# One core, mLSTM and RWKV block: 65 columns of state per head, the second tile's values copied before its skip gate, and the first tile's output products moved behind the ffn's

## The chip, the cores and the metric

The kernel runs on one core of a Trainium2 chip. The metric is the device time of one execution in microseconds; lower is better. The engines are named TensorE (PE in profiles; PEld is its loading of stationary operands), VectorE (DVE), ScalarE (ACT), GpSimd (POOL) and SyncE (SP, which issues the DMAs).

## The reference

Input x is 16 sequences of 512 tokens of 256 features. The output is x + mLSTM(LN(x)) + FFN(LN(x)), cut here to what matters (biases are left out):

```python
xn  = layernorm(x)                                   # features of the ffn
xa  = layernorm(xn) * ln_g + ln_b                    # features of the mLSTM
x_t = xa @ W_up_l.T;  r_t = xa @ W_up_r.T
x_c = silu(conv4(x_t))                               # four taps along the features
q, k = x_c @ W_q.T, x_c @ W_k.T / 8;  v = x_t @ W_v.T      # 8 heads of 64
i, f = 15 * tanh((x_c @ [W_i, W_f].T) / 15);  o = sigmoid(x_t @ W_o.T)
# over the tokens, for each head: state c (64x64), n (64), m (scalar)
m_t = max(f + m, i);  c = exp(f - m_t + m) * c + exp(i - m_t) * v k^T;  n likewise with k
h   = o * (c q) / max(n q, 1)
out1 = ((headnorm(h) * mh_g + mh_b + x_c @ W_skip.T) * silu(r_t)) @ W_down.T
# ffn on xn: a = mu * xn + (1 - mu) * xn_previous_token
out2 = sigmoid(a_r @ W_r.T) * (square(relu(a_k @ W_k.T)) @ W_v.T)
```

## The kernel before, in words

After a preparation (weights turned, folded and split) the kernel walks over 16 sequences. `body(b)` does one sequence; 15 of them run in a loop, the last is written out once more. A sequence is two halves (`h`) of 256 tokens, a half is two tiles (`c`) of 128 tokens. In each half every engine does two tiles of the mLSTM for this half, and then the front of the next half: transposes of x, the conv, the ffn, the gates, q and k. There are 32 halves; the last has no front to prepare.

Products in full precision of f32 weights are done as three products of f32r parts, high by high, high by low and low by high (`three`, L725; `tokens`, L799). VectorE makes the low parts: `x_low`, `mix_low` (0 for the ffn's k, 1 for its r), `conv_low`, `gt_low`; ScalarE the high parts. The products inside the recurrence (scores, state products, v products, state update) are plain f32; such a product of TensorE is two instructions in the trace.

All orders are written out by hand: each engine has a list of calls, and each call waits for semaphores. Eight PSUM banks are used: four are a ring (`ring`) that products take in the order of `ring_order`, each place when its user of four uses ago is emptied; two are `sc_ps` for scores; two are `num_ps` for numerators.

The recurrence is done a tile at a time. `maxima` (L810) spreads the running maxima, ScalarE's `tile` (L1100) makes the decay matrix `dec` by exponentials, GpSimd's `mask` (L1186) makes it causal, `scores` (L820) are k times q per head, `weigh_scores` (L1467) multiplies both. `numerators` (L852) adds the state products (L860: state with the decayed q) and the v products (L868: `dec` with `v_sb`) into `num_ps`, with a 65th column per head for the denominator. `state_update` (L872) makes the new part of the state in `sc_ps`, and `update_state` (L1504) adds it. Heads come in pairs: a state tile of 128 rows holds two heads, and each product spans 130 columns (`PW`), 65 for each head. Off the diagonal `state` and the columns between heads in `v_sb` are zero, and so two heads share a product.

VectorE's list for the second tile is, in this order: biases of o and r, `x_normalise`, `skip`, `silu_r`, `q_decayed`, `k_weighted`, `weigh_scores`, `gate_skip` (L1444, skip times the gate r), `v_copy` (L1475, v into `v_sb`), `x_low`, `mix`, `divide_and_gate` (L1482: denominators, decay of the state, division, output gate L1501), `mix_low(0)` (L1340), `head_stats` (L1517). Then `gt_low(0)`, `mix_low(1)`, `conv_silu`, `conv_low`, `result(0)`, `add_bias("o")`, in h = 0 `update_state`, and the gate rows.

GpSimd's list (L1244): `mask(0)`, `front_scale`, `gain(0)`, `norm_scale(0)`, `mask(1)`, `norm(0)`, `front_base` (two adds, L1162 and L1164), `gain(1)` (L1195, waits for `gate_skip`), `norm_scale(1)`, `norm(1)`, `front_kact`, `front_kact_low`, `front_add`.

TensorE's list behind the two tiles is `half_end` (L906): transposes of the first tile's output (`gt_transposes`), conv, `ffn_k`, `down(0)`, `ffn_r`, o, gates, q, q, k, `ffn_v`, the second tile's transposes, k, cols, `down(1)`.

Of the kernel before, what the change touches and what calls it, by code (L numbers as in the profile page):

```python
# [8 lines left out]
ALU = mybir.AluOpType  # L9
# [11 lines left out]
HALF_END = [("gt", 0), None, None, None, ("down", 0), None, None, None, None, None, None, None, ("gt", 1), None, None,  # L21
# [50 lines left out]
def mlstm_rwkv_block(nc, x, ln_g, ln_b, mh_g, mh_b, W_up_l, b_up_l, W_up_r, b_up_r, W_down, b_down,  # L72
# [18 lines left out]
    PW = 2 * (HD + 1)  # L91
# [6 lines left out]
    with keep:  # L98
# [486 lines left out]
        v_sb = sb("v_sb", [T, H * PW + HD + 1])  # L585
# [5 lines left out]
        state = sb("state", [T, PAIRS, PW])  # L591
# [56 lines left out]
        buffers_cleared = sem("buffers_cleared")  # L648
# [12 lines left out]
        SC_USES = 3 * 4 - 1  # L661

        def sc_use(b, h, c, k):
            return b * SC_USES + (3 * (2 * h + c) + k)

        def sc_free(b, h, c, k):

            return b * SC_USES + (3 * (2 * h + c) + k + 1)

# [32 lines left out]
        def _(pe):  # L702
# [107 lines left out]
            def maxima(b, h, c, n):  # L810

                pe.wait_ge(parts_ready, 2 * n + 1)
                for j in range(2):
                    pe.wait_ge(sc_emptied[j], sc_free(b, h, c, 0))
# [5 lines left out]
            def scores(b, h, c):  # L820

                t = slice(c * T, (c + 1) * T)
                for j in range(2):
                    pe.wait_ge(sc_emptied[j], sc_free(b, h, c, 1))
# [27 lines left out]
            def numerators(kind, b, h, c):  # L852
# [6 lines left out]
                for j in range(PAIRS):  # L859
                    pe.matmul(num_ps[:, j // 2, j % 2 * PW:(j % 2 + 1) * PW], q_dec[:, j, :], state[:, j, :],  # L860
                              start=j % 2 == 0, stop=False, skip_group_check=True)
                emptied(kind, b, ("v", h, c))
                for i in range(2):
                    pe.wait_ge(sc_emptied[i], sc_free(b, h, c, 2))
# [792 lines left out]
```

## Time and profile before

| | |
|---|---|
| median of 3 runs | 1810.36 us (1810.28 to 1810.9) |
| profiled execution | 1808.74 us |
| its span, first to last instruction | 1807.0 us |
| mean granted TensorE clock | 0.994 of full |
| busy: TensorE, VectorE, GpSimd, ScalarE | 93%, 81%, 59%, 40% |

The profile is of one execution. A row of a timeline is start and length in us, engine, line of the kernel, operation, names (out<-in), shapes and count; several equal instructions in a row are one line. What stands in brackets is the time that the engine stood idle ahead of the row, and who ended it. Products are pipelined: a product's length reaches past the start of the next one, and so distances between starts are used. The span repeats itself: a sequence takes 108.2 us, and its two halves differ little.

### The profile page before, as it was taken

To read this page: it belongs to the slowest core of one execution; us is meant where nothing else is said; L and a number is where in the kernel's file an instruction comes from. 1 tells how busy PE (TensorE), PEld (TensorE's weight loads), DVE (VectorE), ACT (ScalarE), POOL (GpSimd) and SP (SyncE) were. 2 spreads that over 40 slices of the span, in tenths; PEclk is the share of its full clock that TensorE was granted. 3 is DMA by queue.
4 is the path that set the end of the run, shared out by engine and by line. 5 is a ranking of instruction groups with operands and counts; after the bars stand their busy time and mean duration, and the time that the engine had idled before them with its cause. 6 is when DMAs were issued, how large, how long until landed. Compare 5 with 4: busy or idle time off the path is not lost.

```text
span 1807.0 us, 37358 instructions
## 1 busy us (share of the span) xinstructions
PE 1688.0 (93%) x12664; PEld 1505.5 (83%) x12664; DVE 1459.4 (81%) x3348; ACT 727.1 (40%) x1761; POOL 1068.5 (59%) x1382
## 2 busy tenths in 40 slices
PE   7899999999999999999999999999999999999996
PEld 4788888888888888888888888888888888888885
DVE  4687888888878888888888878888888888888784
ACT  3444334443434444434444434444434444434441
POOL 7266555666555666555666555666555666555664
PEclk9999999999999999999999999999999999999998
DMA  7000000000000000000000000000000000000000
GB/s 219 7 10 13 9 6 12 12 9 12 9 6 12 12 9 12 9 6 12 12 9 12 9 6 12 12 9 12 9 6 12 12 9 12 10 5 12 12 6 8
DMA packets 26377, 26.72 MB, mean 15 GB/s; under 512 B 4320, under 2 KB 22624, under 8 KB 26352
## 3 DMA queue, kind: packets, MB, share of 16 engines
q1 hardware_dynamic: 23888, 26.39, 4.6%
q10 hardware_dynamic: 2464, 0.01, 0.1%
q8 instruction: 14, 0.23, 0.1%
q14 instruction: 11, 0.09, 0.0%
HBM read 18.00 MB, written 8.39 MB: 15 GB/s over the span
## 4 chain that ended last, share of the span: by engine, by line
PE 31%; DVE 31%; issue 19%; POOL 10%; ACT 4%; POOLq 0%; DVEq 0%; ACTq 0%
PE ring L727 7%; PE ring L728 5%; PE ring L729 5%; DVE sk L1446 3%; PE ring L805 3%; PE ring L807 3%; PE ring L806 3%; DVE mixed_lo L1340 3%; POOL mh_sc L1223 3%; DVE dec L1472 3%; DVE row_F L1377 3%; DVE row_M L1382 3%; DVE mixed L1329 2%; DVE row_m L1379 2%; DVE v_sb L1479 2%
## 5 line engine op out<-in xcount | busy, mean ns | idle before, releaser
L1108 ACT ACTIVATE dec<-sc_ps,cols_aw 128x128 f32<-128x128 f32 x512 | 139.4, 383 | 398.4 <-PE sc_ps L816 398.4
L868 PE MATMUL num_ps<-v_sb,dec 128*128 128x130 f32 x1024 | 128.1, 278 | 51.5 <-DVE v_sb L1479 51.5
L1192 POOL TENSOR_SCALAR_AFFINE_SELECT dec<-dec 128x1024 f32<-128x1024 f32 x64 | 70.2, 1096 | 174.3 <-ACT dec L1108 165.8
L868 PEld LDWEIGHTS num_ps<-v_sb,dec 128*128 128x128 f32 x1024 | 119.2, 191 | 57.5 <-issue 53.6
L727 PE MATMUL ring<-xc_hi,wk_hi 128*128 128x256 f32 x512 | 148.0, 289 | 9.1 <-ACT q_t L1082 9.1
L728 PE MATMUL ring<-xc_lo,wq_hi 128*128 128x256 f32 x512 | 144.8, 283 | 0.0
L729 PE MATMUL ring<-xc_hi,wq_lo 128*128 128x256 f32 x512 | 144.8, 283 | 0.0
L728 PE MATMUL ring<-xc_lo,wk_hi 128*128 128x256 f32 x512 | 144.8, 283 | 0.0
L727 PE MATMUL ring<-xc_hi,wq_hi 128*128 128x256 f32 x512 | 144.8, 283 | 0.0
L729 PE MATMUL ring<-xc_hi,wk_lo 128*128 128x256 f32 x512 | 144.7, 283 | 0.0
L1184 POOL TENSOR_TENSOR base<-base,xa 128x512 f32<-128x512 f32 x32 | 41.0, 1281 | 168.7 <-DVE xa L1411 168.7
L1215 POOL TENSOR_TENSOR mh_sc<-mh_st 128x8 f32<-128x8 f32 x64 | 13.5, 211 | 196.0 <-DVE mh_st L1524 196.0
L1198 POOL TENSOR_TENSOR sr<-sr,mhg_all 128x512 f32<-128x512 f32 x64 | 89.3, 1395 | 48.6 <-DVE sk L1446 43.7
L727 PEld LDWEIGHTS ring<-xc_hi,wk_hi 128*128 128x128 f32 x512 | 98.0, 191 | 16.4 <-ACT q_t L1082 16.4
L1223 POOL TENSOR_TENSOR mh_sc<-mh_sc,minus_half 128x8 f32<-128x8 f32 x64 | 105.7, 1652 | 5.0
L805 PE MATMUL ring<-ws_hi,xc_hi 128*128 128x512 f32 x256 | 105.1, 410 | 0.0
L807 PE MATMUL ring<-ws_hi,xc_lo 128*128 128x512 f32 x256 | 100.8, 394 | 0.0
L806 PE MATMUL ring<-ws_lo,xc_hi 128*128 128x512 f32 x256 | 100.7, 394 | 0.0
L1442 DVE TENSOR_TENSOR sk<-ring,bs_all 128x512 f32<-128x512 f32 x64 | 44.1, 689 | 68.1 <-PE ring L807 68.1
L729 PEld LDWEIGHTS ring<-xc_hi,wq_lo 128*128 128x128 f32 x512 | 98.1, 192 | 0.0
L728 PEld LDWEIGHTS ring<-xc_lo,wk_hi 128*128 128x128 f32 x512 | 98.1, 192 | 0.0
L727 PEld LDWEIGHTS ring<-xc_hi,wq_hi 128*128 128x128 f32 x512 | 98.0, 191 | 0.1
(264 smaller groups left out, 6081.9 us busy)
## 6 DMA issues: line engine op xcount, KB each, us to landing
xin<-in_L_attn_x_dram SPq DMA_DIRECT2D x32, 256.0 KB, 2.8
out_dram<-base SPq DMA_DIRECT2D x64, 128.0 KB, 1.7
stage<-in_L_attn_W_q_dram SPq DMA_DIRECT2D x1, 1024.0 KB, 7.4
stage<-in_L_attn_W_k_dram SPq DMA_DIRECT2D x1, 1024.0 KB, 10.0
stage<-in_L_attn_W_v_dram SPq DMA_DIRECT2D x1, 1024.0 KB, 6.2
stage<-in_L_attn_W_o_dram SPq DMA_DIRECT2D x1, 1024.0 KB, 8.4
stage<-in_L_attn_W_skip_dram SPq DMA_DIRECT2D x1, 1024.0 KB, 10.6
ul<-in_L_attn_W_up_l_dram SPq DMA_DIRECT2D x1, 512.0 KB, 5.0
```

Source lines behind the costliest of these rows:

```text
L727: pe.matmul(dst, w[0], act[0], start=first, stop=False, skip_group_check=True)
L728: pe.matmul(dst, w[0], act[1], start=False, stop=False, skip_group_check=True)
L729: return pe.matmul(dst, w[1], act[0], start=False, stop=last, skip_group_check=True)
L805: pe.matmul(bank, lhs[0], w[0][:, k, :], start=k == 0, stop=False)
L806: pe.matmul(bank, lhs[0], w[1][:, k, :], start=False, stop=False)
L807: mm = pe.matmul(bank, lhs[1], w[0][:, k, :], start=False, stop=k == nk - 1)
L868: mm = pe.matmul(num_ps[:, j // 2, j % 2 * PW:(j % 2 + 1) * PW], dec[:, i, j, :], v_sb[:, at:at + PW], start=False, stop=i == 1, skip_grou ...
L1108: ins = nc.scalar.activation(dec[:, j, i, :], sc_ps[:, j, i * T:(i + 1) * T], ACT.Exp, scale=-1.0, bias=cols_aw[:, c, hd:hd + 1])
L1192: nc.gpsimd.affine_select(out=d, in_=d, compare_op=ALU.is_ge, fill=0.0, base=0, pattern=[[0, H], [1, T]], channel_multiplier=-1).then_inc( ...
L1198: nc.gpsimd.tensor_tensor(sr[c][:], sr[c][:], mhg_all[:], ALU.mult).then_inc(gain_ready, 1)
L1223: link(nc.gpsimd.tensor_tensor(rstd, q, minus_half[:], ALU.pow))
L1340: nc.vector.tensor_tensor(flat(lo), flat(mix), flat(hi).bitcast(F32), ALU.subtract).then_inc(mix_lo_ready, 1)
```

## The change

The state keeps 65 columns per head pair's row half: head 2j in rows 0 to 63, head 2j+1 in rows 64 to 127 (`state` is 128 x 4 x 65 for 128 x 4 x 130), and `v_sb` holds the heads without zero columns between them. State products become one per head (64 rows, 65 columns, one PSUM bank per row half), v products have 65 columns, the state update is one product per head into one bank, with the two heads of a pair in the two partition halves. `update_state` becomes one operation, the decay works on half the columns, and the second `sc_ps` bank is free after `weigh_scores`. Zeroing of `v_sb` at the start goes.

For the second tile VectorE does `v_copy` straight behind `weigh_scores`, and `gate_skip` behind `divide_and_gate` and both `mix_low`. `mix_low(1)` so comes ahead of the second tile's `head_stats`.

TensorE does the first tile's output transposes behind `ffn_k` and `down(0)` behind o; ScalarE, VectorE and the order of the ring follow: ScalarE's copy comes behind the conv's, VectorE's `gt_low(0)` behind `conv_silu`, and `add_bias("o")` ahead of `result(0)`.

```diff
-HALF_END = [("gt", 0), None, None, None, ("down", 0), None, None, None, None, None, None, None, ("gt", 1), None, None,
+HALF_END = [None, None, None, ("gt", 0), None, None, ("down", 0), None, None, None, None, None, ("gt", 1), None, None,
             ("down", 1)]
...
-    PW = 2 * (HD + 1)
+    HW = HD + 1
...
-        v_sb = sb("v_sb", [T, H * PW + HD + 1])
+        v_sb = sb("v_sb", [T, H * HW])
...
-        state = sb("state", [T, PAIRS, PW])
+        state = sb("state", [T, PAIRS, HW])
...
-        SC_USES = 3 * 4 - 1
+        SC_TURNS = (3, 2)
+        SC_USES = (3 * 4 - 1, 2 * 4)
...
                 for j in range(PAIRS):
-                    pe.matmul(num_ps[:, j // 2, j % 2 * PW:(j % 2 + 1) * PW], q_dec[:, j, :], state[:, j, :],
-                              start=j % 2 == 0, stop=False, skip_group_check=True)
+                    for i in range(2):
+                        p = slice(HD * i, HD * (i + 1))
+                        pe.matmul(num_ps[:, i, j * HW:(j + 1) * HW], q_dec[p, j, :], state[p, j, :],
+                                  start=j == 0, stop=False, skip_group_check=True)
...
                         hd = 2 * j + i
-                        at = (HD + 1) + PW * hd - (HD + 1) * i
-                        mm = pe.matmul(num_ps[:, j // 2, j % 2 * PW:(j % 2 + 1) * PW], dec[:, i, j, :],
-                                       v_sb[:, at:at + PW], start=False, stop=i == 1, skip_group_check=True)
+                        mm = pe.matmul(num_ps[:, i, j * HW:(j + 1) * HW], dec[:, i, j, :],
+                                       v_sb[:, hd * HW:(hd + 1) * HW], start=False, stop=True, skip_group_check=True)
...
-                for j in range(2):
+                for j in range(PAIRS):
                     for i in range(2):
-                        pr = 2 * j + i
-                        at = (HD + 1) + PW * 2 * pr
-                        rhs = v_sb[:, at:at + 2 * PW].rearrange("p (s w) -> p s w", s=2)[:, :, 0:HD + 1]
-                        mm = pe.matmul(sc_ps[:, j, i * PW:(i + 1) * PW], k_w[:, pr * T:(pr + 1) * T], rhs,
-                                       start=i == 0, stop=True, skip_group_check=True)
-                    mm.then_inc(sc_filled[j], 1)
+                        hd = 2 * j + i
+                        mm = pe.matmul(sc_ps[HD * i:HD * (i + 1), 0, j * HW:(j + 1) * HW],
+                                       k_w[:, hd * HD:(hd + 1) * HD], v_sb[:, hd * HW:(hd + 1) * HW],
+                                       start=j == 0, stop=True, skip_group_check=True)
+                mm.then_inc(sc_filled[0], 1)
...
-                gt_transposes(kind, b, h, 0, n)
                 if front:
                     conv(*ahead, (h + 1) % 2)
                     ffn_k(*ahead, n + 1)
-                down(kind, b, h, 0)
+                gt_transposes(kind, b, h, 0, n)
                 if front:
                     ffn_r(*ahead, n + 1)
                     tokens(*ahead, 0, "o", xa_t[(h + 1) % 2], wo, KD)
+                down(kind, b, h, 0)
+                if front:
                     gates(*ahead, n + 1)
...
+                    if front:
+                        front_conv(kind, b, h + 1, n + 1)
                     gt_copy(kind, b, h, 0)
                     if front:
-                        front_conv(kind, b, h + 1, n + 1)
                         front_conv_high(n + 1)
...
-                for j in range(2):
-                    dve.wait_ge(sc_filled[j], sc_use(b, h, c, 3))
-                    chunk = sc_ps[:, j, 0:2 * PW].rearrange("p (i w) -> p i w", i=2)
-                    for s in range(2):
-                        p = slice(s * HD, (s + 1) * HD)
-                        w = slice(s * (HD + 1), (s + 1) * (HD + 1))
-                        own = state[p, 2 * j:2 * j + 2, w]
-                        ins = nc.vector.tensor_tensor(own, own, chunk[p, :, w], ALU.add)
-                    ins.then_inc(sc_emptied[j], 1)
+                dve.wait_ge(sc_filled[0], sc_use(b, h, c, 3, 0))
+                chunk = sc_ps[:, 0, 0:PAIRS * HW].rearrange("p (j w) -> p j w", j=PAIRS)
+                nc.vector.tensor_tensor(state[:], state[:], chunk, ALU.add).then_inc(sc_emptied[0], 1)
...
                         weigh_scores(b, h, c)
-                        gate_skip(b, h, c)
-                        if c == 1:
+                        if c == 0:
+                            gate_skip(b, h, 0)
+                        else:
                             v_copy(kind, b, h, 1)
                             if front:
                                 x_low(kind, b, h + 1, n + 1, h2)
                                 mix(kind, b, h + 1, n + 1, h2)
                         divide_and_gate(kind, b, h, c)
-                        if c == 1 and front:
-                            mix_low(n + 1, 0)
+                        if c == 1:
+                            if front:
+                                mix_low(n + 1, 0)
+                                mix_low(n + 1, 1)
+                            gate_skip(b, h, 1)
                         if c == 0:
                             update_state(b, h, 0)
                         head_stats(b, h, c)
+                    if front:
+                        conv_silu(n + 1)
                     gt_low(kind, b, h, 0)
                     if front:
-                        mix_low(n + 1, 1)
-                        conv_silu(n + 1)
                         conv_low(n + 1)
+                        add_bias(kind, b, h + 1, 0, "o")
                     result(kind, b, h, 0)
-                    if front:
-                        add_bias(kind, b, h + 1, 0, "o")
```

## Rows read from the trace of the kernel before

**Rows 1.** The page, busy us (share of the span) of each engine.

```profile
PE 1688.0 (93%) x12664; PEld 1505.5 (83%) x12664; DVE 1459.4 (81%) x3348; ACT 727.1 (40%) x1761; POOL 1068.5 (59%) x1382
```

**Rows 2.** Waits, whole span: engine, line, releaser: us in total, times, longest.

```profile
PE num_ps L868 <- DVE v_sb L1479: 51.5, 32, 2.1
...
PE ring L727 <- DVE mixed_lo L1340: 28.9, 31, 1.1
...
PE ring L727 <- ACT q_t L1082: 9.1, 31, 0.3
```

**Rows 3.** Timeline of TensorE's products in one half (h = 1), 795 to 850.

```profile
795.08 1.95 PE L868 MATMUL num_ps<-v_sb,dec 128*128 128x130 f32 x16
...
804.08 0.61 PE L849 MATMUL ring<-ident,k_t 128*128 128x128 f32 x4
804.62 1.16 PE L829 MATMUL sc_ps<-q_t,k_t 64*128 64x128 f32 x16
805.71 0.66 PE L721 MATMUL ring<-ident,xf 128*128 128x128 f32 x4
...
808.04 1.05 PE L860 MATMUL num_ps<-state,q_dec 128*128 128x130 f32 x8
810.69 2.05 PE L868 MATMUL num_ps<-v_sb,dec 128*128 128x130 f32 x16 [1.60 <-DVE v_sb L1479]
...
817.34 0.39 PE L727 MATMUL ring<-mixed_hi,fk_hi 128*128 128x256 f32 x1 [1.11 <-DVE mixed_lo L1340]
...
819.04 0.36 PE L727 MATMUL ring<-wd_hi,gt_hi 128*128 128x256 f32 x1
...
820.54 0.27 PE L727 MATMUL ring<-fr_hi,mixed_hi 128*128 128x256 f32 x1
...
823.35 0.28 PE L774 MATMUL ring<-xc_hi,wif 128*104 128x256 f32 x1
...
832.91 0.28 PE L727 MATMUL ring<-fv_hi,kact_hi 128*128 128x256 f32 x1
...
849.02 1.17 PE L868 MATMUL num_ps<-v_sb,dec 128*128 128x130 f32 x9
```

**Rows 4.** Timeline of VectorE in the same half, 795 to 818.

```profile
795.38 0.68 DVE L1446 TENSOR_TENSOR sk<-sk,sr 128x512 f32<-128x512 f32 x1
...
797.15 0.82 DVE L1490 TENSOR_TENSOR state<-state,carry 128x520 f32<-128x520 f32 x1
...
799.45 1.20 DVE L1514 TENSOR_TENSOR state<-state,sc_ps 64x130 f32<-64x130 f32 x4
...
808.61 1.36 DVE L1446 TENSOR_TENSOR sk<-sk,sr 128x512 f32<-128x512 f32 x1
809.89 0.68 DVE L1479 TENSOR_TENSOR v_sb<-ring,bv_all 128x512 f32<-128x512 f32 x1
...
814.08 1.52 DVE L1501 SCALAR_TENSOR_TENSOR hid<-th_o,hid 128x512 f32<-128x512 f32 x1
815.53 1.76 DVE L1340 TENSOR_TENSOR mixed_lo<-mixed,mixed_hi 128x512 fp32r<-128x512 f32 x1
```

**Rows 5.** Timeline of GpSimd in the same half, 806 to 833.

```profile
806.17 1.10 POOL L1192 TENSOR_SCALAR_AFFINE_SELECT dec<-dec 128x1024 f32<-128x1024 f32 x1 [0.27 <-POOL mh_sc L1223]
...
813.77 1.29 POOL L1164 TENSOR_TENSOR base<-base,bd_all 128x512 f32<-128x512 f32 x1
815.21 1.53 POOL L1198 TENSOR_TENSOR sr<-sr,mhg_all 128x512 f32<-128x512 f32 x1 [0.16 <-POOL base L1164]
818.39 0.21 POOL L1215 TENSOR_TENSOR mh_sc<-mh_st 128x8 f32<-128x8 f32 x1 [1.65 <-DVE mh_st L1524]
...
831.11 1.41 POOL L1178 TENSOR_TENSOR kact_lo<-kact,kact_hi 128x512 fp32r<-128x512 f32 x1 [0.74 <-ACT kact_hi L1036]
```

**Rows 6.** Loads of stationary operands by line, 300 to 1700: busy us, mean ns, idle.

```profile
L868 PEld LDWEIGHTS num_ps<-v_sb,dec 128*128 128x128 f32 x832 | 96.8, 191 | 46.4 <-issue 46.4
...
L776 PEld LDWEIGHTS ring<-xc_lo,wif 128*40 128x40 f32 x104 | 11.9, 114 | 1.8
```

More of the change, by code:

```diff
@@ L647, in mlstm_rwkv_block @@
         out_stored = [sem(f"out_stored{c}") for c in range(2)]
-        buffers_cleared = sem("buffers_cleared")
         buffers_ready = sem("buffers_ready")
@@ L658, in mlstm_rwkv_block, with sc_use, sc_free @@
         pool_tile_step = sem("pool_tile_step")
-        SC_USES = 3 * 4 - 1
[L663 to L668, printed above, removed]
+        SC_TURNS = (3, 2)
+        SC_USES = (3 * 4 - 1, 2 * 4)
+        def sc_use(b, h, c, k, j):
+            return b * SC_USES[j] + (SC_TURNS[j] * (2 * h + c) + k)
+        def sc_free(b, h, c, k, j):
+            return b * SC_USES[j] + (SC_TURNS[j] * (2 * h + c) + k + 1)
         def tile_of(b, h, c):
@@ L813, in maxima @@
                 for j in range(2):
-                    pe.wait_ge(sc_emptied[j], sc_free(b, h, c, 0))
+                    pe.wait_ge(sc_emptied[j], sc_free(b, h, c, 0, j))
                     for i in range(4):
@@ L823, in scores @@
                 for j in range(2):
-                    pe.wait_ge(sc_emptied[j], sc_free(b, h, c, 1))
+                    pe.wait_ge(sc_emptied[j], sc_free(b, h, c, 1, j))
                 for i in range(PAIRS):
@@ L1104, in tile @@
                 for j in range(2):
-                    act.wait_ge(sc_filled[j], sc_use(b, h, c, 1))
+                    act.wait_ge(sc_filled[j], sc_use(b, h, c, 1, j))
                     for i in range(4):
@@ L1188, in mask @@
                 for j in range(2):
-                    pool.wait_ge(sc_emptied[j], sc_free(b, h, c, 1))
+                    pool.wait_ge(sc_emptied[j], sc_free(b, h, c, 1, j))
                 settle(pool, pool_settled)
@@ L1423, in reset_state @@
                 dve.wait_ge(state_cleared, b + 1)
-                nc.vector.memset(state[0:HD, :, HD:HD + 1], 1.0)
-                nc.vector.memset(state[HD:T, :, PW - 1:PW], 1.0).then_inc(state_reset, 1)
+                nc.vector.memset(state[:, :, HD:HW], 1.0).then_inc(state_reset, 1)
             def add_bias(kind, b, h, c, use):
@@ L1470, in weigh_scores @@
                 for j in range(2):
-                    dve.wait_ge(sc_filled[j], sc_use(b, h, c, 2))
+                    dve.wait_ge(sc_filled[j], sc_use(b, h, c, 2, j))
                     nc.vector.tensor_tensor(dec[:, j], sc_ps[:, j, :].rearrange("p (i t) -> p i t", i=PAIRS),
@@ L1477, in v_copy @@
                 bank, emptied = filled(kind, b, ("v", h, c))
-                dst = v_sb[:, HD + 1:].rearrange("p (h w) -> p h w", h=H)[:, :, 0:HD]
+                dst = v_sb[:].rearrange("p (h w) -> p h w", h=H)[:, :, 0:HD]
                 nc.vector.tensor_tensor(dst, bank.rearrange("p (h d) -> p h d", h=H),
@@ L1485, in divide_and_gate @@
                 dve.wait_ge(num_filled, t + 1)
-                num = num_ps[:, :, 0:4 * (HD + 1)].rearrange("p j (i w) -> p j i w", i=4)
+                num = num_ps[:, :, 0:PAIRS * HW].rearrange("p i (j w) -> p i j w", j=PAIRS)
                 nc.vector.tensor_scalar(den[:], num[:, :, :, HD], 1.0, None, ALU.max).then_inc(den_ready, 1)
                 if not (h == 1 and c == 1):
-                    nc.vector.tensor_tensor(state[:], state[:], carry[:].unsqueeze(2).to_broadcast([T, PAIRS, PW]),
+                    nc.vector.tensor_tensor(state[:], state[:], carry[:].unsqueeze(2).to_broadcast([T, PAIRS, HW]),
                                             ALU.mult).then_inc(state_decayed, 1)
@@ L1494, in divide_and_gate @@
                 dve.wait_ge(den_ready, 2 * t + 2)
-                nc.vector.tensor_tensor(hid[c][:].rearrange("p (j i) d -> p j i d", j=2), num[:, :, :, 0:HD],
+                nc.vector.tensor_tensor(hid[c][:].rearrange("p (j i) d -> p i j d", i=2), num[:, :, :, 0:HD],
                                         den[:].unsqueeze(3).to_broadcast([T, 2, 4, HD]),
@@ L1612, in _ @@
             nc.vector.memset(row_m[0][:, 0:1], 0.0)
-            nc.vector.memset(v_sb[:], 0.0).then_inc(buffers_cleared, 1)
-            dve.wait_ge(buffers_cleared, 1)
-            nc.vector.memset(v_sb[:, HD + 1:].rearrange("p (h w) -> p h w", h=H)[:, :, HD:HD + 1],
-                             1.0).then_inc(buffers_ready, 1)
+            nc.vector.memset(v_sb[:].rearrange("p (h w) -> p h w", h=H)[:, :, HD:HW], 1.0).then_inc(buffers_ready, 1)
             x_low("first", 0, 0, 0, 0)
```

2 lines of the change are left out of this document (1 added, 1 removed).

## Prediction

> **What bounds the kernel.** I read the page first, then the list of waits, then one half in order of time on TensorE, VectorE and GpSimd. TensorE is busy 93% of the span [rows 1]; the other engines are well below it. The list of waits says what the rest is: in each of some 31 halves TensorE stands still three times, 1.6 us for the second tile's values (`v_copy`), 0.9 us for the low half of the ffn's mix (`mix_low(0)`) and 0.3 us for ScalarE's copy of q [rows 2]. So the kernel is bound by TensorE, with two holes where VectorE is late. Only what shortens TensorE's own list, or closes a hole without opening one, moves the end.
>
> Where the holes are is seen in one half [rows 3]. I cut it in three: A, from the first tile's v products (795.08) to the second's (810.69), 15.61 us; B, from there to the gates of the next half (823.35), 12.66; C, from there to the next first tile (849.02), 25.67. The hole of 1.60 us ends A, that of 1.11 lies in B. VectorE is without a pause ahead of both [rows 4]: it adds four state pieces (1.20), takes the statistics, and in the second tile does the skip gate (1.36) before the value copy. The reader is to see how the same operation has two prices: the skip gate takes 0.68 in the first tile and 1.36 in the second, where two GpSimd operations run beside it; the output gate at 814.08 takes 1.52 and ends 0.55 after GpSimd's bias add of 813.77 does, and `mix_low(0)` takes 1.76 and ends 0.55 after GpSimd's gain of 815.21 does [rows 4, 5]. An operation of VectorE on two SBUF operands waits here for the running GpSimd operation, then needs its 0.55 us.
>
> **The change, part by part: A.** Without its hole TensorE would start the second v products at 808.04 + 8 x 0.112 = 808.94, so A would be 13.86 (0.112 is the pitch of the v products: sixteen instructions in 1.95, the last one 0.27 long [rows 3]).
>
> v products: sixteen instructions stay, each streams 65 columns for 130. But each still loads a block of 128 columns, and loads take (191 - 114) / (128 - 40) = 0.88 ns a column [rows 6], an estimated 0.112 for 128: as long as the pitch now. A shorter stream under the same load gains nothing: 0. The bounds are -0.9 us (the load is no limit, 16 x 0.056) and +0.9 (the load does not hide behind the shorter stream); the row nearest, the v products' own loads, says 0.
>
> State products: eight instructions on 128 rows become sixteen on 64. The scores have that form: sixteen take 1.09 to the next group, so about 0.11 a pair, two at a time [rows 3]. Eight pairs are 0.9, as now. New is the change of form: four transposes of 0.11 (0.61 with the last one's 0.27) take 0.54 before the scores, and the scores 1.09 for 0.9, so 0.3 for going in and out. In the second tile this is added (+0.3); in the first the scores stand right ahead, so the way out only moves behind the state products (0).
>
> State update: eight products of 0.112 (0.90) become sixteen with loads of 64 columns and streams of 65, 0.06 each. If two column halves run at once like two row halves: 0.5; in line: 1.0. No row shows it; I take 0.5 by the scores, -0.4, and keep both.
>
> TensorE alone thus needs 13.86 + 0.3 - 0.4 = 13.76 for A. VectorE's part of A loses the four adds for one of 260 columns (1.20 to about 0.43, between 0.30 for 130 columns and 0.69 for 512), half the decay (0.82 to 0.43) and the skip gate ahead of the copy (808.61 to 809.89, 1.28): 2.4 in all, to 13.2 [rows 4]. So VectorE arrives before TensorE and the copy waits for the v tokens: these are out some 0.16 after 808.04 (a last product stands 0.27, of which 0.11 is its pitch), the copy and its hand-over take 0.80 (809.89 to 810.69), so 809.0 at the earliest, 13.9. I take 13.8: A loses 1.8.
>
> **B.** From the value copy on, VectorE's list is as before until the output gate. GpSimd's is later against it: the mask now ends 1.3 us ahead of the copy and not 2.6 (807.27 against 809.89 [rows 4, 5]), while its way from the mask to the end of the bias add (815.06, 7.8 long) loses the 0.3 that the skip gate made it wait. The output gate so falls between the two base adds, and `mix_low(0)` waits for the second add where it now waits for the gain, as the gain hangs on the skip gate, which comes later. Copy start to the end of `mix_low(0)`: gate asked 4.2 after the copy, first add out at 4.6, second at 6.2 to 6.3, plus 0.6, is 6.9 where it was 7.4 (809.89 to 817.29). The product `ffn_k` starts 0.5 earlier. The first output transposes, which lie in the hole today for nothing, come behind `ffn_k`: 4 x 0.11 = +0.45. `down(0)` no longer starts behind a drained queue (`ffn_k` to `down(0)` 1.70, against 1.50 for the twelve products after it): -0.2. B loses 0.3. What covers the moved work: `down(0)` needs the ring place of `ffn_k`, which ScalarE empties only behind the conv's high halves. Ahead of that stand `mix_low(1)`, the skip gate, the statistics (1.1, from 817.29 to 818.39), two conv operations, ScalarE's high half and the emptying itself: at 0.65 for each 512-wide operation, estimated from the undisturbed rows of 0.68, about 5.0 after `mix_low(0)`. TensorE gets there after 1.42 + 0.45 + 1.4 + 1.4 = 4.7 to 4.8. So there it is even, and up to 0.3 may be lost; the gates' own need, the conv's low halves, comes 0.6 ahead. Bounds of B: -0.7 and +0.1. In h = 0 halves the second tile's update shrinks inside the hole, worth nothing.
>
> **C.** Nothing in it shrinks. Late next is GpSimd: `kact_low` ends at 832.52 and `ffn_v` starts at 832.91, so 0.35 of slack [rows 3, 5]. With the gain (1.3) now between the skip gate and the norm's scales, that chain starts 2.7 after `mix_low(0)` for 1.1 today (818.39 after 817.29), and TensorE's way from there to the gates grows by 0.3 only. Against that, the scales' small operations meet fewer of VectorE's. Between 0 and +0.7; I take 0, as the first 0.3 are given back at k1, which waits 0.3 for ScalarE anyway.
>
> **Sum.** A comes 32 times, B and C 31 times: 32 x 1.8 + 31 x 0.3 = 67 us. The profiled execution took 1808.74 (span 1807.0), the median of the runs is 1810.36, 1.6 above it. 1808.7 - 67 + 1.6 = 1743.
>
> **Rivals.**
>
> GpSimd is late at `ffn_v`. For it: the slack of 0.35 and the gain put into the chain. Against: the chain began 1.1 us earlier in the half, by VectorE's shorter first tile. At +0.7 a half: 1743 + 31 x 0.7 = 1765. Chance 0.20.
>
> The 64-row loads run one after the other, so that sixteen state products take 16 x 0.11 = 1.8 and not 0.9; the column halves of the update as well. Then A is 13.86 + 0.9 + 0.3 + 0.1 = 15.1 (-0.5), C +0.9, B -0.3: +0.1 a half, so no change, 1800 to 1820. Against: the pairs of the scores, at 0.11 [rows 3]. The Trainium skill, "TensorE: Matmul & The Clock Gate", section "LDWEIGHTS (loading the stationary operand)", states that a load's time goes by its columns and that fewer rows do not shorten it. By that rule alone halving the rows buys nothing, and this rival is its price; rows 6 agree on the columns, and the scores speak for two loads at a time. Chance 0.11.
>
> Slower: a load that no longer hides behind a stream half as long, 0.112 + 0.056 = 0.165 an instruction in both tiles' v products and in the pairs of the state. A half has 48 such steps (32 of v, 16 pairs) that stand on the path: 48 x 0.053 = 2.5 against 2.1 gained, +0.4 a half, 1823. It decides from a pitch of 0.156. Against: today's loads of 0.112 hide wholly [rows 3, 6]. Chance 0.05.
>
> The forecast has 0.64. The first rival is faster too; of the second I give 0.04 to faster, 0.03 to no change and 0.04 to slower, where 0.2% (3.6 us) is what a measurement of this kernel can tell. Faster 0.88, same 0.03, slower 0.09. The forecast's own range is 1720 to 1762: A between -2.2 and -1.5, B between -0.7 and 0. With the first rival to its upper bound: 1720 to 1778; the two others, less than 2 in 10, stay outside.
>
> **What would show it.** The wait of the v products for `v_sb` should be gone or under 0.2 us; A near 13.8; the state update near 0.5, the v products' pitch still 0.11. `ffn_k` should still wait for `mixed_lo`, with more idle time than now, since transposes and update no longer fill it. `mix_low(0)` should end 0.55 behind the base add, and the second skip gate take 0.68. I am wrong if `ffn_v` or `down(0)` shows a wait of its own, if the v products' pitch moves off 0.11, or if sixteen state products take over 1.2.

## The result, and the profile after

The kernel after takes 1769.32 us (median of 4 runs, 1769.0 to 1769.64) against 1810.32 before in the same comparison: ratio 0.9775, 95% interval 0.9764 to 0.9787. It is faster by 41 us where 67 were forecast. The forecast's own range, 1720 to 1762, is missed by 7 us; the time lies only in the wider range, 1720 to 1778, which takes in the first rival. That rival's 1765 came nearer than the likeliest case, 1743, which was 26 us off.

Page of the kernel after: busy us of each engine. TensorE's share rose from the 93% of [rows 1] to 96%.

```profile
span 1767.9 us, 39229 instructions
...
PE 1688.6 (96%) x13560; PEld 1489.2 (84%) x13560; DVE 1401.7 (79%) x3187; ACT 722.0 (41%) x1761; POOL 1053.4 (60%) x1382
```

List of waits of the kernel after, TensorE's own: the 51.5 us for `v_sb` of [rows 2] are gone. `mixed_lo` fell from 28.9 to 18.9, ScalarE's q copy grew from 9.1 to 15.5, and a wait stands here that before had not, `ffn_v`'s for `kact_lo`. It is one of the signs that the prediction had named for being wrong.

```profile
PE ring L727 <- DVE mixed_lo L1342: 18.9, 31, 0.8
PE ring L727 <- ACT q_t L1083: 15.5, 31, 0.5
PE ring L727 <- POOL kact_lo L1180: 13.8, 31, 0.5
```

Timeline of TensorE's products in one half of the kernel after (h = 1), for [rows 3]:

```profile
779.67 2.00 PE L869 MATMUL num_ps<-v_sb,dec 128*128 128x65 f32 x16
781.60 0.69 PE L879 MATMUL sc_ps<-v_sb,k_w 128*64 128x65 f32 x16
782.22 0.50 PE L805 MATMUL ring<-wo_hi,xa_t_hi 128*128 128x512 f32 x1
...
792.69 1.11 PE L862 MATMUL num_ps<-state,q_dec 64*128 64x65 f32 x16
793.73 2.00 PE L869 MATMUL num_ps<-v_sb,dec 128*128 128x65 f32 x16
...
799.45 0.39 PE L727 MATMUL ring<-mixed_hi,fk_hi 128*128 128x256 f32 x1 [0.84 <-DVE mixed_lo L1342]
...
805.94 0.28 PE L774 MATMUL ring<-xc_hi,wif 128*104 128x256 f32 x1
...
816.07 0.39 PE L727 MATMUL ring<-fv_hi,kact_hi 128*128 128x256 f32 x1 [0.41 <-POOL kact_lo L1180]
...
818.73 0.39 PE L727 MATMUL ring<-xc_hi,wk_hi 128*128 128x256 f32 x1 [0.53 <-ACT q_t L1083]
...
832.38 0.88 PE L869 MATMUL num_ps<-v_sb,dec 128*128 128x65 f32 x6
```

By the unrounded starts A, from 779.67 to 793.73, is 14.05 us (before 15.62), B, to 805.94, 12.22 (12.66), and C, to 832.38, 26.43 (25.67). The differences are -1.57, -0.44 and +0.77. 32 x 1.57 + 31 x (0.44 - 0.77) = 40, near the 41 measured. So C is where the expected gain went.

What ends C's waits is seen on three engines. Timelines of VectorE, GpSimd and ScalarE in the same half of the kernel after:

```profile
799.92 0.68 DVE L1447 TENSOR_TENSOR sk<-sk,sr 128x512 f32<-128x512 f32 x1
...
809.76 1.38 DVE L1375 TENSOR_SCALAR row_i<-row_i 8x256 f32<-8x256 f32 x1 [0.79 <-ACT row_f L1066]
811.07 0.27 DVE L1376 TENSOR_SCALAR row_f<-row_f 8x256 f32<-8x256 f32 x1
...
816.67 0.41 DVE L1395 TENSOR_TENSOR row_i<-row_m,row_M 8x256 f32<-8x256 f32 x1
```

```profile
800.68 1.29 POOL L1200 TENSOR_TENSOR sr<-sr,mhg_all 128x512 f32<-128x512 f32 x1 [1.83 <-DVE sk L1447]
801.92 0.66 POOL L1217 TENSOR_TENSOR mh_sc<-mh_st 128x8 f32<-128x8 f32 x1
...
809.71 1.29 POOL L1235 TENSOR_TENSOR hid<-hid,sr 128x512 f32<-128x512 f32 x1
...
814.63 1.39 POOL L1180 TENSOR_TENSOR kact_lo<-kact,kact_hi 128x512 fp32r<-128x512 f32 x1 [0.74 <-ACT kact_hi L1037]
```

```profile
817.11 0.42 ACT L1075 ACTIVATE rows_aw<-row_f 8x256 f32<-8x256 f32 x1 [2.56 <-DVE row_i L1395]
...
817.87 0.81 ACT L1083 ACTIVATE q_t<-ring,q_bias 128x256 f32<-128x256 f32 x2
```

The reader is to see two chains. GpSimd goes from the second skip gate (until 800.60) through gain, scales and norm to `kact_lo`, which `ffn_v` waits for. VectorE's gate rows end at 817.08; ScalarE does the exponentials on them, and behind these in its queue the copy of q whose bank k1 needs. And the chains touch: the factor 15 on `row_i` takes 1.38 us, its twin on `row_f` 0.27. It began 0.05 after GpSimd's norm operation and ended 0.14 after that one's end. In the kernel before it was asked for later in GpSimd's norm operation, took 0.46, and by the unrounded times also ended 0.14 after that one's end. Timelines of VectorE and GpSimd in the kernel before, with the last row operation:

```profile
827.17 0.46 DVE L1373 TENSOR_SCALAR row_i<-row_i 8x256 f32<-8x256 f32 x1 [0.79 <-ACT row_f L1065]
...
833.17 0.41 DVE L1393 TENSOR_TENSOR row_i<-row_m,row_M 8x256 f32<-8x256 f32 x1
```

```profile
826.20 1.28 POOL L1233 TENSOR_TENSOR hid<-hid,sr 128x512 f32<-128x512 f32 x1
```

In every run below that leaves the factor on VectorE and the statistics in their place, the median of this distance is 0.14 too.

**The measure used below.** Counted from the second tile's v products, k1 starts where the rows' end plus 1.66 puts it, in both kernels: before 22.89 + 1.66 = 24.55, after 23.35 + 1.66 = 25.01. (Where it doesn't, it follows `ffn_v` by 1.88 at full clock.) So a half is A, then "to k1", then "k1 to v". All runs, medians over the halves with h = 1, in us; the last three columns count from the second v products as well:

| run | time | ratio to before, 95% | A | gates | k1 | k1 to v | scales start | kact_lo ends | rows end |
|---|---|---|---|---|---|---|---|---|---|
| before | 1810.3 | | 15.62 | 12.66 | 24.55 | 13.79 | 7.69 | 21.83 | 22.89 |
| after | 1769.3 | 0.9764-0.9787 | 14.05 | 12.22 | 25.01 | 13.64 | 8.19 | 22.29 | 23.35 |
| layout alone | 1777.2 | 0.9797-0.9830 | 14.80 | 12.67 | 24.55 | 13.64 | 7.68 | 21.83 | 22.89 |
| copy alone | 1804.9 | 0.9956-0.9981 | 14.34 | 13.45 | 25.48 | 13.78 | 8.70 | 22.77 | 23.82 |
| order alone | 1833.1 | 1.0109-1.0143 | 15.62 | 12.84 | 25.24 | 13.75 | 7.69 | 22.51 | 23.58 |
| layout and copy | 1769.0 | 0.9757-0.9790 | 14.04 | 12.97 | 24.94 | 13.64 | 8.18 | 22.22 | 23.28 |
| factor on ScalarE | 1758.0 | 0.9695-0.9728 | 14.04 | 12.22 | 24.45 | 13.63 | 8.21 | 22.51 | 22.79 |
| statistics first | 1826.3 | 1.0064-1.0098 | 14.04 | 11.94 | 27.44 | 13.60 | 7.38 | 24.15 | 23.03 |
| statistics and factor | 1830.3 | 1.0095-1.0129 | 14.04 | 11.94 | 27.23 | 13.61 | 7.37 | 24.00 | 22.88 |
| all three edits | 1829.9 | 1.0085-1.0118 | 14.04 | 10.88 | 26.19 | 13.84 | 6.29 | 22.93 | 21.81 |
| bias behind kact_low | 1781.7 | 0.9819-0.9852 | 14.04 | 11.12 | 24.91 | 13.63 | 7.11 | 21.21 | 23.25 |
| kact earlier | 1765.0 | 0.9734-0.9767 | 14.04 | 12.21 | 24.85 | 13.64 | 8.20 | 21.80 | 23.20 |
| kact and factor | 1757.1 | 0.9690-0.9722 | 14.04 | 12.22 | 24.47 | 13.63 | 8.21 | 21.76 | 22.82 |
| three moves | 1735.3 | 0.9571-0.9603 | 14.04 | 11.12 | 22.67 | 15.10 | 7.10 | 20.72 | 22.11 |

### The profile page after: what moved, and what is told of

It is laid out like the page before. It is cut to its first block, busy times and chain, and to the rows that moved or that the text cites. A ratio compares the mean times of both kernels' runs of the same rounds, so it can differ in the third digit from the quotient of the medians.

```text
span 1767.9 us, 39229 instructions
## 1 busy us (share of the span) xinstructions
PE 1688.6 (96%) x13560; PEld 1489.2 (84%) x13560; DVE 1401.7 (79%) x3187; ACT 722.0 (41%) x1761; POOL 1053.4 (60%) x1382
## 4 chain that ended last, share of the span: by engine, by line
PE 63%; DVE 20%; issue 8%; ACT 4%; POOL 0%; DVEq 0%; POOLq 0%; ACTq 0%
PE ring L805 9%; PE ring L806 8%; PE ring L807 8%; PE ring L727 7%; PE ring L728 5%; PE ring L729 5%; PE sc_ps L829 4%; PE num_ps L869 4%; DVE row_F L1379 3%; DVE mixed L1331 3%; DVE row_M L1384 3%; DVE row_m L1381 2%; DVE mixed_lo L1342 2%; PE ring L721 2%; PE sc_ps L816 2%
## 5 line engine op out<-in xcount | busy, mean ns | idle before, releaser
L727 PE MATMUL ring<-xc_hi,wk_hi 128*128 128x256 f32 x512 | 148.0, 289 | 15.5 <-ACT q_t L1083 15.5
L1200 POOL TENSOR_TENSOR sr<-sr,mhg_all 128x512 f32<-128x512 f32 x64 | 81.8, 1278 | 111.7 <-DVE sk L1447 111.7
L869 PE MATMUL num_ps<-v_sb,dec 128*128 128x65 f32 x1024 | 127.9, 278 | 0.2
L729 PEld LDWEIGHTS ring<-xc_hi,wk_lo 128*128 128x128 f32 x512 | 97.7, 191 | 0.0
```

The source lines that it names most:

```text
L727: pe.matmul(dst, w[0], act[0], start=first, stop=False, skip_group_check=True)
L729: return pe.matmul(dst, w[1], act[0], start=False, stop=last, skip_group_check=True)
L869: mm = pe.matmul(num_ps[:, i, j * HW:(j + 1) * HW], dec[:, i, j, :], v_sb[:, hd * HW:(hd + 1) * HW], start=False, stop=True, skip_group_ch ...
L1200: nc.gpsimd.tensor_tensor(sr[c][:], sr[c][:], mhg_all[:], ALU.mult).then_inc(gain_ready, 1)
```

## The experiments

Theory 1: C is set by the late gate rows, at k1. Theory 2: it is set by `kact_lo`, at `ffn_v`. First the parts of the change by themselves.

**Layout alone.** The order of all engines is as before. The edit is shown against the kernel after, for VectorE's list alone.

```diff
-                        if c == 0:
-                            gate_skip(b, h, 0)
-                        else:
+                        gate_skip(b, h, c)
+                        if c == 1:
...
-                        if c == 1:
-                            if front:
-                                mix_low(n + 1, 0)
-                                mix_low(n + 1, 1)
-                            gate_skip(b, h, 1)
+                        if c == 1 and front:
+                            mix_low(n + 1, 0)
```

> The kernel before with the 65-column layout alone: state, values and their sums hold 65 columns a head and the update writes two 64-column blocks; VectorE, ScalarE and TensorE keep the order of before. The prediction's own terms for this part: TensorE's v and update products 0.4 us a half shorter, 0.3 us a half of going between the forms of a product, so about nothing on TensorE itself; what is left is VectorE, whose decay (0.82 us a tile) and four state adds (1.20 us) shrink ahead of the second tile's value copy, so that 1.0 to 1.4 us of the 1.60 us wait of the v products goes. If so: 32 halves by 1.1 us, 1810 - 35 = 1775 us. Rival: the 64-column form costs as much as these give back (TensorE's own time up by 0.4 us or more a half): 1790 to 1800 us.

The time falls by 33 us, the main part of the gain, and near the 1775 us expected. The v products' wait falls from 1.60 to 0.70, as VectorE's state work ahead of the copy shrinks; A falls by 0.81. "k1 to v" loses 0.15 more. k1 stands where it stood to 0.01.

**Copy alone.** The widths, and TensorE's order, are those of before.

```diff
-                        gate_skip(b, h, c)
-                        if c == 1:
+                        if c == 0:
+                            gate_skip(b, h, 0)
+                        else:
                             v_copy(kind, b, h, 1)
...
+                                mix_low(n + 1, 1)
+                            gate_skip(b, h, 1)
```

> The kernel before with VectorE's order alone changed around the second tile: the value copy ahead of the gated skip (0.68 us), both mix_low parts behind the division, the skip behind them. Widths and TensorE's order are those of before. If the wait of the second tile's v products is set by the value copy's place: 0.7 us a half less wait at most, part of it lost where the skip now lies ahead of what follows: 1810 - 10 to 20 = 1790 to 1800 us, likeliest 1796. Rival: the copy waits for the bank and not for VectorE, so its place says nothing: 1810 us.

The time falls by 6 us, less than the 10 to 20 expected. A gains 1.27, and 0.94 of that is lost up to k1: the scales start 1.0 later, `kact_lo` and the rows end 0.94 later. On the way there two new holes open, at the first tile's transposes and its `down`. Timeline of TensorE in this run:

```profile
811.67 0.65 PE L890 MATMUL ring<-ident,hid 128*128 128x128 f32 x4 [0.78 <-POOL hid L1234]
...
817.99 0.36 PE L727 MATMUL ring<-wd_hi,gt_hi 128*128 128x256 f32 x1 [1.23 <-DVE gt_lo L1348]
```

**Order alone.** Only the places of the transposes and of `down` change, with the copies that serve them; VectorE does `mix_low(1)` and `conv_silu` ahead of `gt_low`, and `add_bias("o")` ahead of `result`.

```diff
-                gt_transposes(kind, b, h, 0, n)
                 if front:
                     conv(*ahead, (h + 1) % 2)
                     ffn_k(*ahead, n + 1)
-                down(kind, b, h, 0)
+                gt_transposes(kind, b, h, 0, n)
```

> The kernel before with TensorE's order alone changed: the first tile's output transposed behind ffn_k, projected behind o, with the copies that serve them moved as the change moves them. Widths and the second tile's value copy are those of before. The prediction gave this part 0.3 us a half: 1800 us. A replay of the dependences from the durations of before gives +0.2 us a half, as with the skip still ahead of the value copy the front's mix_low is no earlier and ffn_k, moved up, waits for it: 1816 us.

The time grows by 23 us; both expected times, 1800 and 1816, were missed. `ffn_k` starts 6.65 after the v products as before, since `mix_low` sets it; the transposes had filled that hole for nothing. And k1 comes 0.70 later. On GpSimd's timeline in this run the first scales operation, 0.21 in [rows 5], takes until 830.28, as long as VectorE is at `mix_low(1)` and the conv operations (828.34 to 830.21):

```profile
828.49 1.79 POOL L1217 TENSOR_TENSOR mh_sc<-mh_st 128x8 f32<-128x8 f32 x1 [1.65 <-DVE mh_st L1526]
```

**Layout and copy, without the order.** The run with the layout alone, plus the copy's edit.

> The kernel before with the 65-column layout and the value copy ahead of the skip, TensorE's order as before: the change without its third part. Alone, the layout gave -33 us, the copy -6, the order +23; added up they would give 1795 us, but all three together gave 1769. If the order part pays only in company (with the copy ahead, the second tile's skip and both mix_low run where the first tile's output was copied, so that its transposes and its projection come too early where they stood before: in the run with the copy alone they waited 0.8 and 1.2 us), this run shows those two holes and lies above 1769: 1777 to 1790 us. If the order part costs here what it cost alone, this run is the best of the three: about 1750 us. If the first two parts only add up: 1771 us.

1769.0, as if the first two parts only added up (1771): the third part is worth nothing here. It brings the gates 0.75 us forward (12.97 to 12.22), and k1 does not move (24.94 to 25.01). Timelines of VectorE and of GpSimd in this run, to be held against those of the kernel after:

```profile
810.19 0.55 DVE L1373 TENSOR_SCALAR row_i<-row_i 8x256 f32<-8x256 f32 x1 [0.79 <-ACT row_f L1065]
```

```profile
801.59 0.20 POOL L1215 TENSOR_TENSOR mh_sc<-mh_st 128x8 f32<-128x8 f32 x1
...
809.30 1.30 POOL L1233 TENSOR_TENSOR hid<-hid,sr 128x512 f32<-128x512 f32 x1
```

The v products start at 793.41 here. The factor 15 is asked for at +16.78 and done at +17.33; in the kernel after it is asked for at +16.03 and done at +17.41. It ends with GpSimd's operation (+17.19 and +17.27) whenever it was asked for. Against the layout alone, the copy's edit gives 0.76 in A and takes 0.39 at k1 (0.63 where h = 0): the scales start 0.50 later, because the gain that stands ahead of them hangs on the skip gate, now behind both `mix_low`.

**Factor 15 on ScalarE,** from here on against the kernel after.

```diff
+                for row in (row_i, row_f):
+                    ins = nc.scalar.activation(row[:], row[:], ACT.Copy, scale=CAP)
...
-                nc.vector.tensor_scalar(row_i[:], row_i[:], CAP, None, ALU.mult)
-                link(nc.vector.tensor_scalar(row_f[:], row_f[:], CAP, None, ALU.mult))
```

> The kernel after, with the factor 15 of the two gate rows put on ScalarE (a Copy with scale behind the tanh) instead of two operations of VectorE, of which the first took 1.38 us (before: 0.46) beside a GpSimd operation. Theory 1 (the 0.77 us that the stretch from the gates to the next v products grew is the late chain of gate rows, whose end k1 waits for): k1's wait falls by 0.5 us and more a half, 1769 - 32 x 0.6 = 1750 us. Theory 2 (the stretch is set by GpSimd's kact_low, for which ffn_v waits 0.4 to 0.5 us, and k1 merely follows): ffn_v starts no earlier, what k1 gives is small: 1765 to 1769 us. A third outcome: the time saved at k1 shows as a longer wait of ffn_v or of the next tile, with the sum unchanged.

The time falls by 11 us against the kernel after, between the times of the two theories. The rows end 0.56 earlier and k1's wait is gone, as theory 1 has it; but `kact_lo` comes at 22.51, and `ffn_v` + 1.88 = 24.45 is now as late as rows + 1.66. The chains are level.

**Statistics ahead of the skip, gain behind the scales;** with the factor on ScalarE; with all three edits.

```diff
+                    scaled = norm_scale(b, h, 1)
                     gain(b, h, 1)
-                    norm(b, h, 1, *norm_scale(b, h, 1))
+                    norm(b, h, 1, *scaled)
...
-                            gate_skip(b, h, 1)
...
                         head_stats(b, h, c)
+                        if c == 1:
+                            gate_skip(b, h, 1)
```

> The kernel after, with the second tile's head statistics put ahead of its gated skip on VectorE, and GpSimd's gain of the second tile (1.5 us) behind its norm scales: GpSimd's chain up to kact_low gets its inputs sooner. Theory 2 (ffn_v's wait for kact_low sets the stretch from the gates to the next v products): the wait of 0.4 to 0.5 us a half goes, 1769 - 15 = 1754 us. Theory 1 (the gate rows set it): ffn_v's wait goes or shrinks but k1's wait grows by as much, about 1769 us; if GpSimd's norm operation moves away from VectorE's factor-15 operation by this, the rows come earlier too, and both theories give about 1750, which the profile's duration of that operation (1.38 us or 0.46) tells apart.

> The two edits together (factor 15 on ScalarE; statistics ahead of the skip and the gain behind the norm scales). If both waits stand in series in the same stretch, one hiding the other, each alone gives little and both together give 0.8 us a half: 1769 - 26 = 1743 us. If either one alone sets it, this run equals the better of the two single ones.

> All three edits to the kernel after (factor 15 on ScalarE, statistics ahead of the skip with the gain behind the norm scales, bias add behind kact_low). If the gains stand in different stretches they add: 1769 - 26 - 15 = 1728 us, 1720 to 1740. If TensorE at 96% busy has little left to give between its waits, or if a moved GpSimd operation slows a VectorE operation elsewhere, it stays above 1745 us.

1826, 1830 and 1830 us: a failed design. The first two expectations were missed, and of the third only its "above 1745" holds. In the first run the scales start 0.8 earlier, but the gain (1.3), which had filled GpSimd's wait for the statistics, now lies in the chain, and `kact_lo` ends 1.86 later. Part of the loss is the clock: where TensorE had stood still for 2.54 us, k1 came 3.23 behind `ffn_v` and not 1.88. In the first run that is so in the halves with h = 1, an estimated 15 x 1.35 = 20 of the 57 us lost; with all three edits it is so in both kinds of halves. The rest says that a delay of `kact_lo` by 1.86 reaches the end, not which wait bound before. TensorE's timeline around `ffn_v` in the first of these runs, and the stretches ahead of the wait, in the wait and in `ffn_v` (columns: length, busy us of the engines, granted clock):

```profile
844.40 0.58 PE L727 MATMUL ring<-fv_hi,kact_hi 128*128 128x256 f32 x1 [2.54 <-POOL kact_lo L1180]
```

```profile
838.80:841.90 3.10, 3.06 (x26) 2.85 (x24) 3.06 (x3) 0.00 (x0) 3.02 (x3) 1.00 0.00 0
841.90:844.40 2.50, 0.00 (x0) 0.00 (x1) 2.47 (x4) 1.75 (x5) 1.71 (x2) 0.93 0.00 0
844.40:847.10 2.70, 2.70 (x12) 2.70 (x13) 2.45 (x9) 1.14 (x4) 0.00 (x0) 0.50 0.00 0
```

**Bias add behind kact_low.**

```diff
                         front_kact_low(n + 1)
+                        front_base_bias(n + 1, (h + 1) % 2)
```

> The kernel after, with GpSimd's second base add (the bias, 1.6 us) deferred until behind kact_low, so that VectorE's mix_low of the next half's input, which took 1.6 us waiting beside it, runs alone. The prediction's term B rests on ffn_k's hole in TensorE's stream (0.84 and 0.42 us in the two halves of a sequence): if it is the slowed mix_low that leaves the hole, it shrinks by 0.4 to 0.8 us, and kact_low is ready 1.6 us sooner as well: 1769 - 13 to 25 = 1744 to 1756 us. If the hole is set by something earlier (the mix operations or the copies from ScalarE), B stays and only ffn_v's wait falls: 1757 to 1769 us.

The time grows by 12 us, above all that was expected (1744 to 1769). `ffn_k`'s hole goes where h = 1 (its start moves from 5.72 to 4.72; where h = 0 only 6.05 to 5.94), and the gates come 1.1 earlier, but the rows end only 0.10 sooner there and 0.87 later where h = 0, as in both a row operation (0.41 in the kernel after) falls on the moved bias add. k1 takes back what `ffn_k` gave. Where h = 1 the scales start 1.08 earlier than in the kernel after, and `kact_lo` and the end of the factor 15 come 1.08 earlier with them. The wait of k1, then VectorE and GpSimd in an h = 1 half of this run, whose second v products start at 800.17:

```profile
PE ring L727 <- ACT q_t L1083: 45.7, 31, 1.5
```

```profile
815.12 1.40 DVE L1380 TENSOR_SCALAR row_i<-row_i 8x256 f32<-8x256 f32 x1 [0.79 <-ACT row_f L1066]
...
821.69 1.40 DVE L1398 TENSOR_TENSOR row_f<-rows_aw,row_M 8x256 f32<-8x256 f32 x1
```

```profile
807.27 0.67 POOL L1220 TENSOR_TENSOR mh_sc<-mh_st 128x8 f32<-128x8 f32 x1
...
815.07 1.29 POOL L1238 TENSOR_TENSOR hid<-hid,sr 128x512 f32<-128x512 f32 x1
...
821.34 1.46 POOL L1169 TENSOR_TENSOR base<-base,bd_all 128x512 f32<-128x512 f32 x1
```

**kact ahead of the last norm operation;** then with the factor on ScalarE.

```diff
                 link(nc.gpsimd.tensor_tensor(flat, flat, sr[c][:], ALU.mult))
+                if between is not None:
+                    between()
```

> The kernel after, with one operation of GpSimd moved: kact (the square, 1.42 us) ahead of the last operation of the second tile's norm, so that ScalarE's copy of its high half (0.74 us of idle time on GpSimd) is covered and kact_low comes 0.74 us sooner. It replaces the failed test of theory 2. Theory 2 (ffn_v's wait for kact_low sets the stretch from the gates to the next v products): 1769 - 31 x 0.43 = 1756 us. Theory 1 (the gate rows set it at k1): ffn_v's wait goes, k1's grows by as much, 1767 to 1771 us; only if a GpSimd operation now falls otherwise on the rows' operations of VectorE does the sum move.

> That move together with the factor 15 on ScalarE. With the factor on ScalarE alone k1 waited no more, and ffn_v waited 0.63 us a half for kact_low: 1758 us. If the two waits stand one behind the other, as theory 1 has it (the later one sets the end), the move is now worth its 0.63 us: 1758 - 31 x 0.63 = 1738 us. If something else is late right behind (the transposes of the second tile, whose norm ends 1.4 us later than without the move; k1 again): 1745 to 1758 us.

1765.0 and 1757.1. `kact_lo` ends 0.49 earlier and `ffn_v` waits no more, yet k1 gains only 0.15: theory 2 falls for the kernel after (it wanted 1756). With the factor on ScalarE the move brings nothing (1758.0 without it): both paths had been level, and the rows, which end no earlier (22.82 for 22.79), set k1. Two of their operations, 0.41 long by themselves, fall on GpSimd's. VectorE, then GpSimd, in the second run:

```profile
805.80 1.33 DVE L1388 TENSOR_TENSOR rows_aw<-row_i,row_F 8x256 f32<-8x256 f32 x1
807.07 1.51 DVE L1389 TENSOR_TENSOR row_M<-row_m,row_F 8x256 f32<-8x256 f32 x1
```

```profile
805.19 1.67 POOL L1243 TENSOR_TENSOR hid<-hid,sk 128x512 f32<-128x512 f32 x1
806.82 1.48 POOL L1185 TENSOR_TENSOR kact_lo<-kact,kact_hi 128x512 fp32r<-128x512 f32 x1
```

**Three moves,** the best version found.

```diff
+                front_heads(kind, b, r, "q", 1)
                 front_kact_high(n)
                 front_exps(kind, b, r, n)
-                front_heads(kind, b, r, "q", 1)
...
                 parts(m_parts, row_M[:], link)
+
+            def front_end(kind, b, r, n, between, link):
+
+                ffn_gate(kind, b, r)
+                between()
                 dve.wait_ge(exp_rows_ready, 2 * n + 2)
                 parts(g_parts, row_g[:], link)
-
-            def front_end(kind, b, r, n, between):
-
-                ffn_gate(kind, b, r)
-                between()
                 cols_copy(kind, b, r, n)
```

(Beside these, the kact edit above, and the bias add behind `front_add`.)

> The kernel after with three moves, each against one wait that the runs so far named and only pushed about. (a) The late gate rows are taken off TensorE's path and left as late as they are: ScalarE copies the second q products ahead of kact's high half and of the two exponentials that wait for the rows (k1's bank is the one that this copy empties), and VectorE does ffn_gate and the second tile's gt_low ahead of the split of the second row. (b) kact ahead of the last norm operation on GpSimd, so that kact_low comes 0.74 us sooner. (c) GpSimd's bias add (1.6 us) behind the ffn's add, where GpSimd otherwise waits 5 us. Theory 1 with the rows binding only through ScalarE's queue: k1's wait (0.53 us a half), ffn_v's (0.41) and ffn_k's hole (0.84) all go, 1769 - 31 x 1.78 = 1714 us. If the rows reach TensorE by another way as well, a wait appears at the columns' transposes or at the second tile's down and takes 0.5 to 1 us a half back: 1730 to 1745 us. Theory 2 (kact_low alone sets the stretch): k1's wait stays whatever ScalarE's order is: 1730 us. If ffn_k's hole has another cause than the bias add, it stays at 0.8 us: 1740 us.

1735.3 us, 34 below the kernel after. k1 starts 0.55 after the rows' end and no longer 1.66, so the rows had bound through ScalarE's queue; k1's and `ffn_v`'s waits are gone. The 21 us that are missing from theory 1's 1714 stand in the waits: in every second half (h = 1) the gate's r projection waits for the copy of the columns, which VectorE does behind the split of the second row, and of that split one operation, 0.41 long by itself, waits beside the moved bias add (until 807.09). `ffn_k` keeps 0.3 in halves with h = 0 (4.0 us). Waits, VectorE and GpSimd of this run:

```profile
PE ring L805 <- DVE cols_aw L1421: 18.4, 15, 1.3
```

```profile
805.91 1.46 DVE L1402 TENSOR_TENSOR row_F<-row_i,g_parts 8x256 f32<-8x256 f32 x1
```

```profile
805.80 1.29 POOL L1184 TENSOR_TENSOR base<-base,bd_all 128x512 f32<-128x512 f32 x1
```

## Why the prediction was right or wrong

**A, -1.57 for -1.8.** The v products' pitch stayed 0.112 and their wait went, as forecast. Going between the forms in the second tile cost 0.24 for 0.3 (v tokens to v products 1.58 + 1.04, before 1.48 and an estimated 0.90). Mis-sized was the update, at -0.05 for -0.4: its sixteen products do run in pairs, 0.62 to the next group for 0.81, but its 64-column form costs at the ends as well (v products to update 1.93 for 1.79). 13.86 + 0.24 - 0.05 is the 14.05 measured. In all, A fell short by 32 x 0.23 = 7 us. On the other side, state and v products of the first tile came 0.15 nearer to the scores, which the forecast had at 0.

**B, -0.44 for -0.3.** `ffn_k` starts 0.92 earlier for 0.5: the output gate fell between the two base adds and `mix_low(0)` waited for the second, as written, but that add was out 6.06 after the copy's start for 6.2 to 6.3, and the v products started 0.94 after it for 0.80. So `ffn_k`'s wait shrank (18.9 us for 28.9), where the prediction had it grow. Behind it `down(0)` stood 0.04, "even". B gave 31 x 0.14 = 4 us more than forecast.

**C, +0.77 for 0: the step that failed,** worth 24 of the 26 us. The upper bound, +0.7, was the nearer one. The chain behind the skip gate was named, and its 0.35 of slack; wrong was "as the first 0.3 are given back at k1, which waits 0.3 for ScalarE anyway". That wait was no slack. It was the end of the gate rows, and these are tied to the same GpSimd chain, through the operation that ends when GpSimd's norm operation does. The prediction had such waits for operations on two SBUF operands; this one has one. So when the skip gate's place made the scales start 0.50 later, `kact_lo` and the rows both slid by 0.46, and k1 with them. The first rival had the chain and the price (1765), but held it to act at `ffn_v` alone; removing that wait alone gave 4 us. What B gained lay ahead of this point and bought nothing: layout and copy without the order take the same time.

One sum of the prediction does not come out: the upper end of the wide range, 1778, is not the sum of the bounds, -1.5 for A, 0 for B and +0.7 for C, which is 1784. Nothing hangs on it here.

That the scales' start moves both chains is seen by comparing layout alone with layout and copy (0.50 later; 0.39 at `kact_lo`, the rows and k1), and the other way round in the run with the bias add behind `kact_low`, which has the copy first and an earlier gain: `kact_lo` and the factor's end follow the scales by their whole 1.08. That k1 then follows too is not shown there, as a later row operation fell on the moved bias add. The two column-form terms of A rest on the traces alone.

The Trainium skill, "SBUF — State Buffer", section "SBUF: two separate sides", calls the port pair of VectorE and GpSimd an exclusive lock that the first comer holds for its whole instruction, also between a VectorE operation in a two-port mode and GpSimd's, and between one with two SBUF inputs and a GpSimd operation that reads SBUF. The factor's 1.38 us, ending with GpSimd's operation, agree with such a lock; it has one SBUF input, and no row shows whether it ran in a two-port mode. The 1.79 us of the GpSimd operation that came second go further than one instruction: it ended 0.07 after the last of three VectorE operations in a row.

## What to carry to other kernels

Measure a gain from the point where the next cross-engine chain is anchored, not from the last product moved: work pulled forward on the bounding engine is given back if what it waits for next hangs on another engine's chain that has not moved. A short wait on the bounding engine is not slack unless its releaser can be shown to come no later. And price the change of order on the helper engines by what they release two steps on: here 0.76 us gained at the copy cost 0.39 at k1.

## What the hardware showed unexpectedly

An operation of VectorE on 8 x 256 values with one SBUF operand took 0.27 alone and 1.38 beside a GpSimd operation; the wait for GpSimd, 1.11, is four times the work.

After TensorE had stood still for 2.54 us in the run with the statistics first, the granted clock of the next 2.7 us was 0.50 (1.2 GHz), and `ffn_v`'s twelve products took 2.73 us for 1.52. Behind the 1.60 us waits of the kernel before the v products kept their pitch of 0.112. But a long wait is not needed: with the layout alone the clock fell to 0.50 for some 3 us in several halves, although TensorE's last wait, for `v_sb`, had been 0.69 us and lay 2 us back. It cost little there, as `ffn_k`'s hole behind it took it up: where h = 1 k1 stood at 24.55 in these halves too, where h = 0 it came 0.2 later. Stretches of that run, the wait and the v products, then the fall and the recovery (columns as above):

```profile
372.40:374.20 1.80, 1.12 (x17) 0.97 (x17) 1.80 (x3) 0.77 (x3) 1.72 (x2) 1.00 0.00 0
374.20:376.20 2.00, 2.00 (x17) 1.99 (x18) 1.89 (x7) 0.42 (x1) 1.92 (x3) 0.98 0.00 0
376.20:379.30 3.10, 3.10 (x15) 3.10 (x16) 3.00 (x6) 1.44 (x3) 2.86 (x3) 0.50 0.17 56
379.30:382.50 3.20, 3.20 (x27) 3.03 (x25) 3.20 (x11) 2.18 (x6) 1.49 (x4) 0.96 0.08 27
```
